# Six small moves of single waits in a fused fp32 kernel: loads, gelus, weight splits and one product

## What was changed

- Fold: two gelus of h run after the first fold, and each of the other six just ahead of one of the eight evictions of the second fold. DVE's split of the next projection comes after the fourth of the eight tiles of h, no longer after the eighth.
- Attend: DVE splits the first two folded weights first, then copies the bias, splits the other six, and makes the two masks last. PE waits for the masks at its first scores and no longer ahead of its loop.
- Interact: SP loads the strengths at step 3, not at the start; DVE halves them at step 6, not 2. SP loads the post rows after the last cosine and state stores of step 14.
- Measure: DVE's weighting of the second tile comes ahead of the third tile's products.

```diff
-            def folds(ri, c):
+            def folds(ri, c, beside=None):
                 for j, (n, kh) in enumerate(FJ):
+                    if beside is not None:
+                        beside(j)
...
-            folds(0, 0)
-            for t in range(TILES):
+            def gelu(t):
                 act.wait_ge(s_ln, t + 1)
                 nc.scalar.activation(h[:, t], h[:, t], ACT.Gelu).then_inc(s_h, 1)
+
+            folds(0, 0)
+            gelu(0)
+            gelu(1)
             turns(0, 1)
-            folds(1, 0)
+            folds(1, 0, lambda j: gelu(j + 2) if j + 2 < TILES else None)
...
                 nc.vector.tensor_tensor(h[:, t], h[:, t], enc.g1[:], ALU.mult).then_inc(s_scaled, 1)
-            turns(0, 1)
+                if t == 3:
+                    turns(0, 1)
...
-            pe.wait_ge(s_far, 2)
...
                     pe.wait_ge(s_nki, 2 * it + 2)
+                    pe.wait_ge(s_far, 2)
...
-            nc.vector.tensor_copy(pick ...).then_inc(s_far, 1)
-            nc.vector.tensor_scalar(far ...).then_inc(s_far, 1)
+            def masks():                      # the same two instructions
...
+            split_weights(0, range(2))
             chunk_bias(0)
-            split_weights(0, range(len(VJ)))
+            split_weights(0, range(2, len(VJ)))
+            masks()
...
-            sp.dma_start(shared.st[:], strength ...).then_inc(shared.s_st, 16)
             for s in range(STEPS + 2):
+                if s == 3:
+                    sp.dma_start(shared.st[:], strength ...).then_inc(shared.s_st, 16)
                 if 2 <= s:
                     store_cosines(s - 2, 0)
                     if s == STEPS:
                         first_tile_cosines(1)
                     store_z(s - 2, 1)
+                    if s == STEPS:
+                        post_rows()
...
                 if s == STEPS - 1:
                     first_tile_cosines(0)
                     first_tile_rest()
-                    post_rows()
...
-                if s == 2:
+                if s == 6:
                     dve.wait_ge(shared.s_st, 16)
...
             gains(1)
+            weight(1, 0)
             mag2_products(2)
+            weight(1, 1)
             dot_products(2)
-            for ri in range(RI):
-                weight(1, ri)
```

More of the change, by code:

```diff
@@ L914, in _ @@
             nc.vector.memset(magc[:], 0.0).then_inc(s_mag, 1)
[L915 to L919, removed]
+            def masks():
+                nc.vector.tensor_copy(pick[:].rearrange("p (n t) -> p n t", t=32),
+                                      const.mask[:].unsqueeze(1).to_broadcast([P, N, 32])).then_inc(s_far, 1)
+                nc.vector.tensor_scalar(far[:].rearrange("p (a t) -> p a t", t=32),
+                                        const.mask[:].unsqueeze(1).to_broadcast([P, RI * N, 32]), -FAR_BELOW, FAR_BELOW,
+                                        ALU.mult, ALU.add).then_inc(s_far, 1)
             def softmax_a(it):
@@ L1222, in post_rows @@
                 sp.dma_start(shared.post_rows, post_w.rearrange("(m p) d -> p m d", p=P)).then_inc(shared.s_post, 16)
-            sp.dma_start(shared.st[:], strength.rearrange("(t p) i j -> p t (i j)", p=P)
-                         .rearrange("p t (i j) -> p t i j", i=N)).then_inc(shared.s_st, 16)
             for s in range(STEPS + 2):
                 n, q = step_of(s)
+                if s == 3:
+                    sp.dma_start(shared.st[:], strength.rearrange("(t p) i j -> p t (i j)", p=P)
+                                 .rearrange("p t (i j) -> p t i j", i=N)).then_inc(shared.s_st, 16)
                 if 2 <= s:
```

## The computation

```python
def enc(W1, b1, g, be, W2, b2):            # once for the real, once for the imaginary side
    h = gelu(layernorm(x @ W1.T + b1, g, be))
    return (h @ W2.T + b2).reshape(B, N, D)
# q, k, v: 512 x 512 projections of both sides (folded with W2 in the kernel)
mag = sqrt(ar**2 + ai**2 + 1e-8) * HD**-0.5
w = softmax(mag)
attn = heads(w @ v) @ Wo.T + bo            # both sides
R, I = complex product of attn with int_Wr[n], int_Wi[n]
f = cos(phase between blocks i and j) * strength[i, j]
sup = einsum('bijd,bjd->bd', f, R), and the same with I
sup = sup / norm(sup)
amp = abs(complex product of sup with meas_M)
out = gelu(layernorm(amp @ post_W.T + post_b, post_g, post_be))
```

## Where the time went without the edit

| What | us |
|---|---|
| Time, median of 3 runs | 1485.35 (1484.62 to 1486.58) |
| Time of the profiled execution | 1482.85 |
| Its span | 1481.0 |
| PE busy | 1363.7 (92% of the span) |
| DVE / ACT / POOL busy | 1038.2 / 874.9 / 272.8 |
| One 128x384 matmul of fold, at the higher clock | 0.34 |
| Load of the strengths (64 KB), from issue to landing | 17.6 |
| SP's wait for PE at L1222 (post rows) | 7.7 |
| PE's idle time before L1850, first of measure | 16.96 |
| SP issues the post rows (L1222) at | 1233.35 |

### Profiler output for the unedited kernel

The page is one execution under the profiler, slowest core; times in us unless marked ns, Lnnn a source line. Parts: engine busy times, 40 slices in busy tenths (PEclk is TensorE's granted clock), DMA queues, the critical chain, the costliest instruction groups (busy, mean ns, idle before and its releaser), DMA issues. The chain is left out here.

```text
span 1481.0 us, 27968 instructions
## 1 busy us (share of the span) xinstructions
PE 1363.7 (92%) x10097; PEld 1263.4 (85%) x10097; DVE 1038.2 (70%) x1872; ACT 874.9 (59%) x1524; POOL 272.8 (18%) x163
## 2 busy tenths in 40 slices
PE   6899989999999999999779999999999985999887
PEld 5799978999999999999778998898888874888775
DVE  5711037889888888888653355669889877799982
ACT  3432337778678777766443345677767774657544
POOL 2500012346227426233211001000100000000000
PEclk9999999999999999999889999999999997999998
DMA  7233320222124114421568458869997874844301
GB/s 240 87 118 117 128 85 21 94 100 99 57 93 162 57 57 142 147 80 57 171 119 210 126 137 232 217 177 288 274 255 221 262 264 158 289 164 171 122 7 57
DMA packets 81314, 217.00 MB, mean 147 GB/s; under 512 B 7584, under 2 KB 14048, under 8 KB 77152
## 3 DMA queue, kind: packets, MB, share of 16 engines
q1 hardware_dynamic: 73952, 174.18, 33.5%
q0 software_dynamic: 7296, 41.95, 13.3%
HBM read 131.69 MB, written 84.41 MB: 146 GB/s over the span
## 5 line engine op out<-in xcount | busy, mean ns | idle before, releaser
L67 PE MATMUL bank<-T_then_woT_then_measT_hi,fold_then_intT_hi 128*128 x768 | 220.7, 287 | 8.9 <-DVE fold_then_intT_lo L978 5.9
L68 PE MATMUL bank<-T_then_woT_then_measT_lo,fold_then_intT_hi 128*128 x768 | 217.8, 284 | 0.0
L69 PE MATMUL bank<-T_then_woT_then_measT_hi,fold_then_intT_lo 128*128 x768 | 217.8, 284 | 0.0
L67 PE MATMUL bank<-q_then_out_parts,T_then_woT_then_measT_hi 128*128 128x256 f32 x512 | 150.5, 294 | 19.1 <-DMA q_then_out_parts<-attended 9.6
L67 PEld LDWEIGHTS bank<-T_then_woT_then_measT_hi,fold_then_intT_hi 128*128 128x128 f32 x768 | 147.8, 193 | 13.0 <-issue 6.5
L67 PE MATMUL bank<-fold_then_intT_hi,attn_hi 128*128 128x512 f32 x384 | 150.3, 391 | 2.2 <-DVE attn_lo L1532 2.2
L68 PE MATMUL bank<-fold_then_intT_lo,attn_hi 128*128 128x512 f32 x384 | 149.6, 390 | 0.0
L69 PE MATMUL bank<-fold_then_intT_hi,attn_lo 128*128 128x512 f32 x384 | 149.5, 389 | 0.0
L68 PEld LDWEIGHTS bank<-T_then_woT_then_measT_lo,fold_then_intT_hi 128*128 128x128 f32 x768 | 148.0, 193 | 0.0
L69 PEld LDWEIGHTS bank<-T_then_woT_then_measT_hi,fold_then_intT_lo 128*128 128x128 f32 x768 | 147.9, 193 | 0.0
L69 PE MATMUL bank<-q_then_out_parts,T_then_woT_then_measT_lo 128*128 128x256 f32 x512 | 146.6, 286 | 0.0
(11 more groups left out here) (251 smaller groups left out, 3697.4 us busy)
## 6 DMA issues: line engine op xcount, KB each, us to landing
attended<-oT_split SPq DMA_DIRECT2D x17, 2048.0 KB, 7.2
q_then_out_parts<-attended POOLq DMA_DIRECT2D x64, 512.0 KB, 8.8
states<-z_out SPq DMA_DIRECT2D x32, 768.0 KB, 4.4
carry<-states SPq DMA_DIRECT2D x34, 512.0 KB, 5.4
folded_weights<-fold_out SPq DMA_DIRECT2D x32, 384.0 KB, 2.3
carry<-folded_weights SPq DMA_DIRECT2D x32, 384.0 KB, 4.6
_of_others_then_products<-states SPq DMA_DIRECT2D x34, 256.0 KB, 6.1
cosines_of_pairs<-cosines SPq DMA_DIRECT2D x34, 256.0 KB, 2.8
```

What stands on the lines that cost most here:

```text
L67: nc.tensor.matmul(out, lh, rh, start=first, stop=False)
L68: nc.tensor.matmul(out, lh, rl, start=False, stop=False)
L69: return nc.tensor.matmul(out, ll, rh, start=False, stop=last)
```

## Forecast, written ahead of the run

PE was taken to bound the kernel, each move being worth the PE idle time it removes. Terms of 7.5, 1.5, 3, 4.5 and 2 us sum to 18.5 us off 1485.35, about 1467 us, range 1461 to 1474.

## Timing with the edit

New time over old: 0.9894, so faster.

The kernel after takes 1469.45 us (median of four runs, 1468.51 to 1470.28), against 1484.98 us for the kernel before (median of four runs, 1484.55 to 1486.58): ratio 0.9894, with a 95% interval of 0.9882 to 0.9907. That is 15.5 us less; the forecast was 1467 us, 18.5 us less than the time it started from. The profiled execution has a span of 1466.9 us against 1481.0.

What follows compares the result with a forecast made beforehand.

Steps and rivals of the forecast that it cites:

- Fold: In fold, gelus between ACT's evictions remove PE's 6.12 us wait and the slow matmuls behind it: 7.5 us.
- End of interact: At interact's end, post rows loaded after the stores free the cosine store and ACT, then bound by the state: 4.5 us.
- Entry of attend: At attend's start, the first split comes nearly 2 us earlier, ahead of masks and bias copy, later loads too: 1.5 us.
- Start of interact: At interact's start, loading the strengths later shortens PE's wait for the attention parts, 4.2 us of it in the stage: 3 us.
- Measure: In measure, weighting the second tile before the third tile's products cuts PE's 3.1 us wait; ACT's inverses come later: 2 us.
- The way to the other side: Strengths' pieces at step 3 delay parts or stores; delayed masks and inverses stall PE: about 1489 us, slower given 0.02.

## Afterwards

### Why the prediction was right in its direction and 3 us too large

**The main cause.** Two waits that one engine's order put on another are gone: PE's 6.12 us for ACT's evictions, which stood behind eight gelus, and ACT's 6.95 us for the cosine store, which SP issued behind the load of the post rows. With the gelus alone moved between ACT's evictions the kernel took 1476.8 us, 7.8 less than before; with the post rows alone moved behind the stores it took 1478.11 us, 6.5 less; with both 1470.74 us, 13.9 of the whole change's 15.5. The range of 1461 to 1474 us held the measured 1469.45 us.

**Fold: right.** The prediction counted 7.5 us for the gelus between ACT's evictions: PE's wait of 6.12 us plus the slow matmuls behind it. The stage lost 7.86 us, and the granted clock over it rose from 0.98 to 1.00. DVE's earlier split of the next projection, also part of the change, is not needed: the stage takes 144.86 us without it and 144.85 us with it.

**End of interact: right.** The prediction counted 4.5 us for the load of the post rows behind the stores, by following the chain from the freed cosine store to the next bound, the state. The stretch lost 4.41 us, and 4.42 us with this move alone. It said nothing of the 1.4 us that measure gained in the profile of this move alone, where PE's second superposition (its sum of the weighted states) ran in 7.41 us, not 9.04, at a granted clock of 1.00, not 0.82, after the same wait.

**Entry of attend: right in size, not seen in the sum.** The prediction counted 1.5 us for splitting the first folded weights ahead of the masks, and the stretch lost 1.51. This move was not run alone. DVE's first two splits no longer stand behind two masks and a bias copy. Of those, the first mask's cast had taken 1.65 us beside POOL's memset; after the change it runs later and takes 0.22 us. The Trainium skill (GPSIMD Engine Reference, the specifications at its head) says that POOL shares its SBUF interfaces with DVE, and that DVE instructions in a 2-port perf mode or with two SBUF inputs contend with it. The trace agrees in that the cast was slow beside the memset; in which mode it ran, no run shows. The splits, which have two inputs, were not slowed: two of them took 1.83 us beside the memsets and 1.90 to 1.92 us without. But 1.27 us went again later in the stage, all of it between PE's wait of 1.7 us for DVE and the next of the kind: around the first, which both kernels have, the granted clock (TensorE's mean clock as a share of its full speed) stayed at 1.00 before and was 0.66 over 4 us after. Only one execution of the whole change has a profile, so whether its other runs lose this too is open.

**Start of interact: the step that failed.** The prediction read the strengths' 17.6 us of landing as the cause of most of PE's wait of 4.2 us for the attention parts, and counted 3 us for loading them later. With the strengths alone moved the kernel took 1485.37 us (ratio 1.0002), the wait became 3.83 us, and the parts landed after 12.1 us, not 12.3. Two transfers that overlapped in time were taken for one that delays the other. Over the six profiles the wait was 4.2 to 4.5 us with the early load and 3.8 or 3.9 us with the late one, so at most 0.7 us was theirs. Most of the 1.59 us that this stretch lost in the profile is not: the kernels with the gelus alone, the post rows alone and both moved, which keep the early load, took 61.54, 60.91 and 61.02 us for it, against 62.39 in the profile of before, and those with the late load 60.57 (the strengths alone moved) and 60.80 us (the whole change).

**Measure: the other step that failed.** The prediction took 2 us off PE's wait for the second tile's weighting, by putting DVE's weighting ahead of the third tile's products. It saw that ACT's inverses would come later, and took only 0.5 us off for that. PE did begin 2.1 us sooner, but ACT, which works in the order of its program, began the inverses 2.5 us later and so evicted the sums 0.8 us later. PE then waited 0.89 us anew, and its lead was down to 0.26 us after the fourth superposition. The stage took 223.72 us, and 223.85 us in the old order with the other two moves. By these two profiles the term was worth 0.1 us.

**What looked like a loss.** The body of interact is 2.09 us longer in the profile after. It is not the change's: with the gelus alone, the post rows alone, both, and the strengths alone moved, the same stretch took 451.65, 451.52, 451.57 and 451.58 us, against 451.87 after. The profile of before, at 449.78 us, is the odd one. In the stretch after, a window of 4 us had a granted clock of 0.68, behind a wait of PE (2.6 us) that was as long before, when the clock stayed at 1.00. Behind the same wait, 4 us had 0.70 to 0.73 in the four kernels with one or two moves. The Trainium skill (TensorE: Matmul & The Clock Gate, section "What's actually happening") says that a gate gives TensorE one of two clocks, 1.2 or 2.4 GHz, by how busy it has been, and that the same kernel gets differing numbers of slow matmuls in different runs. The trace agrees: equal waits, and means of 1.00 and 0.68.

**The way to the other side** was 1489 us, by the later strengths, the delayed masks and the delayed inverses. The strengths alone cost nothing that the runs show (ratio 1.0002), PE has no wait for the masks after the change, and the late inverses took back only what PE had gained in measure.

The two failed terms came to 5 us, against at most 0.8 us shown. The clock in measure gave back 1.4 us that the prediction had not counted. That was luck, and part of why the total missed by only 3 us.

### What to carry to other kernels

Look for a bottleneck engine that waits for another engine's next instruction in line, where what stands ahead of it in that line is needed only later: moving that can give the whole wait, as it did with the gelus (7.8 us for a wait of 6.12 us and the slow matmuls behind it) and the post rows. Follow such a move to the next bound on every engine that reads the moved results, since a product put off for PE's sake can come back through ACT's queue. A slow DMA beside a wait is not its cause until the waiting transfer itself lands sooner without it.

### What was not expected of the hardware

The same wait is followed by a slow spell of PE in one profile and not in another: a 1.7 us wait by a granted clock of 1.00 or 0.66, one of 3.15 us by 1.00 or 0.82. Behind the latter, ahead of the second superposition of measure, the profiles divide cleanly. Where PE had stood 17.0 to 17.2 us at the start of measure (before, the gelus alone, the strengths alone), the superposition took 9.04 us; where it had stood 12.5 us (the post rows alone, both), 7.41 us. The whole change also had 12.5 us and 7.41 us, but a wait of only 0.80 us ahead of it. Why, is open.

The strengths are 64 KB in about a thousand packets of under 512 bytes: the profile before counts 1120 of these around this load, and 80 where it is made later. They took 17.6 us to land, beside a store of 2 MB and four loads of 512 KB, which landed after 10.7 and 12.3 us.
